# A graph attention layer in split fp32: z = M'x as seven half-size block products instead of four full chunks, in 15 of 16 groups

### What is the reference?

```python
output = einsum('bni,io->bno', x, weight)
q = einsum('bni,io->bno', x, wq)
k = einsum('bni,io->bno', x, wk)
alpha = einsum('bno,bmo->bnm', q, k)
alpha = maximum(alpha, 0.0) * (adj != 0)
alpha = softmax(alpha, axis=1)
y = x + einsum('bnm,bmo->bno', alpha, output)
return (y - mean(y)) / sqrt(var(y) + 1e-5)      # over the last axis
```

### Which lines change?

z is a product of two 512 x 512 matrices. For all groups but the first it is now made from 256 x 256 blocks by a scheme of seven block products (one level of the Strassen-Winograd scheme) in place of eight. Four sums of blocks of M are made once (`add_m`), by VectorE; four sums of blocks of x-transposed are made in each group by GpSimd (`add_t`), one group ahead, and split into high and low by ScalarE and GpSimd (`t_part`). On TensorE a block product is 12 matmuls of 256 columns. Products 1, 6, 7 and 4 accumulate in one PSUM bank one on top of another, with copies to SBUF in between (`keep`); VectorE adds the rest (`add_up`). Two of the low parts of z move from VectorE to GpSimd (`added_part`).

VectorE's turn of x moves from between the parts of z to behind the softmax (`rest`), a group further ahead. The residual sum is now made in place in `x_sb`, and `y` is gone; the sync engine's order of loads and stores changes with it. Steps 0, 1 and 2 are written out, with orders of their own. wk is turned into `parts` instead of `tileT`, and tile 0 of the first group is loaded and turned earlier. In the last group, v tile 0 is made in three chunks ahead of the logits and one behind (before: two and two), and three of the four chunks of the first half of the last v tile are made ahead of the attended tiles (before: all four behind attended tile 1).

```diff
+        Z_ORDER = (1, 2, 6, 5, 7, 4, 3)
+        T_ORDER = (1, 0, 2, 3)
+        A11, A21, A12, A22 = range(4)
+        LEFT = {1: A11, 2: A12, 4: A22, 5: 4, 6: 5, 7: 6, 3: 7}
+        RIGHT_SUM = {5: 0, 6: 1, 7: 2, 4: 3}
+        Z_BANK = {1: 0, 6: 0, 7: 0, 4: 0, 2: 1, 5: 2, 3: 2}
+        V_BANK = (1, 0, 2, 3)
+        FIRST_V_BANK = (0, 1, 2, 3)
...
+            step(1, 0, 1, second=True)
+            step(2, 1, 0, third=True)
+            step(3, 1, 1)
+            with engine.Fori(0, (G - 6) // 2) as i:
+                step(2 * i + 4, i + 2, 0)
+                step(2 * i + 5, i + 2, 1)
+            step(G - 2, (G - 2) // 2, 0)
             step(G - 1, (G - 1) // 2, 1, last=True)
...
+            for g in range(G - 1):
+                if g + 3 < G - 1:
+                    load_turned(g + 3)
+                store(g)
+                if g + 2 < G:
+                    load_rows(g + 2)
...
+            def right(k, slot, kk, t):
+                if k in RIGHT_SUM:
+                    return t_split[:, RIGHT_SUM[k], kk, t, :]
+                c = kk if k == 1 else H + kk
+                n = 1 if k == 3 else 0
+                return xT[:, slot, c, t, n * W:(n + 1) * W]
+            def z_product(g, slot, k):
+                if k in RIGHT_SUM:
+                    pe.wait_ge(t_low, 4 * (g - 1) + T_ORDER.index(RIGHT_SUM[k]) + 1)
+                for j in range(H):
+                    mm = split_product(product[Z_BANK[k]][:, j * W:(j + 1) * W],
+                                       lambda c, s: m_split[:, LEFT[k], c, s, j * P:(j + 1) * P],
+                                       lambda c, s: right(k, slot, c, s), chunks=range(H), starts=k in (1, 2, 5) and j == 0,
+                                       last=H - 1, goes_on=True)
+                mm.then_inc(z_done, 1)
...
+            def step(g, half, slot, first=False, second=False, third=False, last=False):
+                if first:
+                    first_step()
+                    return
+                pe.wait_ge(turned_low, halves_before(g) + 2)
+                pe.wait_ge(v_low, R if second else R * g - R + 2)
+                z_product(g, slot, 1)
+                z_product(g, slot, 2)
+                if second:
+                    pe.wait_ge(m_sums_low, H)
+                pe.wait_ge(z_kept, 3 * (g - 1) + 1)
+                z_product(g, slot, 6)
+                pe.wait_ge(v_low, R * g - R + 3)
+                z_product(g, slot, 5)
+                pe.wait_ge(z_kept, 3 * (g - 1) + 2)
+                z_product(g, slot, 7)
+                for r in (0, 1):
+                    attend(g - 1, r)
+                pe.wait_ge(z_kept, 3 * (g - 1) + 3)
+                z_product(g, slot, 4)
+                for r in (2, 3):
+                    attend(g - 1, r)
+                pe.wait_ge(z_added, 3 * (g - 1) + 2)
+                z_product(g, slot, 3)
                 if last:
                     end_of(g, slot)
                     return
-                for r in range(1 if first else R):
-                    pe.wait_ge(z_low, C * g + r + 1)
-                    v_tile(slot, r)
-                    if r == 0:
-                        logits_of(g, slot)
-                if first:
-                    pe.wait_ge(v_low, R)
+                pe.wait_ge(z_added, 3 * (g - 1) + 1)
+                v_tile(slot, 0)
+                logits_of(g, slot)
+                v_tile(slot, 1)
+                v_tile(slot, 2)
+                v_tile(slot, 3)
...
             def end_of(g, slot):
-                pe.wait_ge(z_low, C * g + 1)
-                for h in range(2):
-                    mm = split_product(product[0][:], lambda c, s: xT[:, slot, c, s, 0:P],
-                                       lambda c, s: w_split[:, c, s, :], chunks=range(h * H, (h + 1) * H))
-                    if h == 0:
+                pe.wait_ge(z_added, 3 * (g - 1) + 1)
+                for chunks in (range(0, 3), range(3, C)):
+                    mm = split_product(product[V_BANK[0]][:], lambda c, s: xT[:, slot, c, s, 0:P],
+                                       lambda c, s: w_split[:, c, s, :], chunks=chunks)
+                    if chunks[0] == 0:
                         logits_of(g, slot)
                 mm.then_inc(v_ready, 1)
                 for r in range(1, END):
                     v_tile(slot, r)
+                v_end_half(0, range(0, 3))
                 attend_end(0, 1)
                 attend_end(1, 2)
-                v_end_half(0)
+                v_end_half(0, range(3, C))
                 attend_end(2, 3)
                 v_end_half(1)
...
+            def keep(g, i, k):
+                act.wait_ge(z_done, z_place(k, g))
+                nc.scalar.copy(parts[:, i], product[0][:]).then_inc(z_kept, 1)
+            def added_part(g, i, J, n):
+                act.wait_ge(z_added, 3 * (g - 1) + i + 1)
+                nc.scalar.copy(z_block(HIGH, J, n), two_rows(parts[:, 3 + i])).then_inc(z_high, 1)
+            def z21_part(g):
+                act.wait_ge(z_done, z_place(4, g))
+                nc.scalar.copy(z_block(HIGH, 1, 0), two_rows(product[0][:])).then_inc(z_high, 1)
+            def first_z_part(i):
+                act.wait_ge(first_z_ready, i + 1)
+                nc.scalar.copy(zT[:, i, HIGH, :], product[i][:]).then_inc(first_z_high, 1)
+            def t_part(g, i):
+                act.wait_ge(t_added, 4 * (g - 1) + i + 1)
+                nc.scalar.copy(t_split[:, i, :, HIGH, :], t_raw[:, i]).then_inc(t_high, 1)
...
+                    else:
+                        keep(g, 0, 1)
+                        if not last:
+                            turn_part(0)
+                            turn_part(1)
+                        keep(g, 1, 6)
+                        added_part(g, 0, 0, 0)
+                        keep(g, 2, 7)
+                        added_part(g, 1, 1, 1)
+                        z21_part(g)
+                        if not last:
+                            t_parts(T_ORDER[0:2])
+                        added_part(g, 2, 0, 1)
+                        if not last:
+                            t_parts(T_ORDER[2:4])
                     act.wait_ge(out_ready, R * g)
                     v_part(g, 0)
+                    if second:
+                        t_parts(T_ORDER[0:2])
+                    else:
+                        normalise(g - 1, 1 - slot)
                     if not last:
                         v_part(g, 1)
-                else:
-                    v_part(g, FIRST_TILES[3], 3)
+                    if second:
...
+            def add_m(k):
+                near, far, sums = parts[:, k], m_banks[H + k], m_sums[k]
+                dve.wait_ge(m_kept, k + 1)
+                dve.wait_ge(m_ready, H + k + 1)
+                dve.wait_ge(wk_low, C)
+                nc.vector.tensor_tensor(sums[:, 0], near[:, W:D], far[:, W:D], ALU.add).then_inc(m_added, 1)
+                nc.vector.tensor_tensor(sums[:, 2], near[:, 0:W], near[:, W:D], ALU.subtract).then_inc(m_added, 1)
+                dve.wait_ge(m_added, 4 * k + 1)
+                nc.vector.tensor_tensor(sums[:, 1], sums[:, 0], near[:, 0:W], ALU.subtract).then_inc(m_added, 1)
+                dve.wait_ge(m_added, 4 * k + 3)
+                nc.vector.tensor_tensor(sums[:, 3], far[:, 0:W], sums[:, 1], ALU.subtract).then_inc(m_added, 1)
+            def m_sums_part(k):
+                dve.wait_ge(m_sums_high, k + 1)
+                nc.vector.tensor_tensor(m_split[:, 4:8, k, LOW, :], m_sums[k], m_split[:, 4:8, k, HIGH, :].bitcast(F32),
+                                        ALU.subtract).then_inc(m_sums_low, 1)
+            def add_up(g, i, k, kept):
+                dve.wait_ge(z_done, z_place(k, g))
+                dve.wait_ge(z_kept, 3 * (g - 1) + kept + 1)
+                nc.vector.tensor_tensor(parts[:, 3 + i], product[Z_BANK[k]][:], parts[:, kept],
+                                        ALU.add).then_inc(z_added, 1)
+            def z21_part(g):
+                dve.wait_ge(z_high, C * (g - 1) + 3)
+                nc.vector.tensor_tensor(z_block(LOW, 1, 0), two_rows(product[0][:]), z_block(HIGH, 1, 0).bitcast(F32),
+                                        ALU.subtract).then_inc(z_low, 1)
+            def z12_part(g):
+                dve.wait_ge(z_high, C * (g - 1) + 4)
+                nc.vector.tensor_tensor(z_block(LOW, 0, 1), two_rows(parts[:, 5]), z_block(HIGH, 0, 1).bitcast(F32),
+                                        ALU.subtract).then_inc(z_low, 1)
...
+            def turn_half(g, h, first=False):
+                dve.wait_ge(x_quads_loaded, 16 * C * (g + 1))
                 if first:
-                    v_part(g, FIRST_TILES[3], 3)
+                    dve.wait_ge(tile_low, R)
                 else:
-                    v_part(g, 0)
+                    dve.wait_ge(t_added, 4 * g)
+                turn(halves_before(g + 1) + h, h, x_quads[:], first)
+            def rest(g, last):
                 fold_and_mask(g)
                 subtract_max(g)
```

(166 more changed lines are left out.)

292 lines of the change are left out of this document (168 added, 124 removed).

### What does the profiler show before the change?

The page is one execution under the profiler, slowest core; times in us unless marked ns, Lnnn a source line. Parts: engine busy times, 40 slices in busy tenths (PEclk is TensorE's granted clock), DMA queues, the critical chain, the costliest instruction groups (busy, mean ns, idle before and its releaser), DMA issues.

```text
span 482.9 us, 6645 instructions
## 1 busy us (share of the span) xinstructions
PE 472.2 (98%) x2335; PEld 399.3 (83%) x2335; DVE 300.9 (62%) x572; ACT 182.1 (38%) x291; POOL 104.6 (22%) x116
## 2 busy tenths in 40 slices
PE   7999999999999999999999999999999999999994
PEld 5888788888888888888888888888888888888884
DVE  4665856657565665756567575656757565675656
ACT  4433343333433334343433434343343434334142
POOL 1103230503113050311305031130503113050013
PEclk9999999999999999999999999999999999999998
DMA  9997119081451808145190814609082450905022
GB/s 208 229 182 189 64 50 213 0 221 41 124 137 50 211 0 192 69 125 135 38 222 0 204 57 116 145 37 223 0 185 76 118 143 25 235 0 174 0 89 87
DMA packets 70873, 55.70 MB, mean 115 GB/s; under 512 B 18640, under 2 KB 53456, under 8 KB 70864
## 3 DMA queue, kind: packets, MB, share of 16 engines
q1 hardware_dynamic: 70416, 55.19, 45.6%
q10 hardware_dynamic: 448, 0.39, 0.3%
HBM read 38.80 MB, written 16.78 MB: 115 GB/s over the span
## 4 chain that ended last, share of the span: by engine, by line
PE 94%; DVE 2%; DMA 1%; ACT 1%; SPq 1%; issue 1%; POOL 0%; POOLq 0%; DVEq 0%; ACTq 0%
PE product L250 70%; PE raw_logits L269 9%; PE attended L303 9%; PE raw_logits L271 3%; PE raw_logits L250 1%; PE attended L250 1%; DMA x_quads<-in_x 1%; SPq L159 0%; DVE zT L529 0%; PE attended L288 0%; SPq L163 0%; DVE blocks L647 0%; DVE logits L616 0%; DVE halfT L517 0%; DVE zT L551 0%
## 5 line engine op out<-in xcount | busy, mean ns | idle before, releaser
L250 PE MATMUL product<-w_split,xT 128*128 128x512 f32 (+1 forms) x780 | 182.1, 388 | 1.7 <-DVE xT L524 1.4
L250 PE MATMUL product<-xT,m_split 128*128 128x512 f32 x768 | 181.7, 389 | 0.0
L250 PEld LDWEIGHTS product<-w_split,xT 128*128 128x128 f32 x780 | 143.7, 188 | 31.7 <-DVE xT L524 1.8
L250 PEld LDWEIGHTS product<-xT,m_split 128*128 128x128 f32 x768 | 144.1, 188 | 29.9
L775 POOL TENSOR_TENSOR xT<-halfT,xT 128x1024 fp32r<-128x1024 f32 x30 | 72.1, 2405 | 301.4 <-ACT xT L400 301.4
L551 DVE TENSOR_TENSOR v<-product,v 128x512 fp32r<-128x512 f32 x63 | 43.4, 689 | 89.6 <-ACT v L428 89.1
L424 ACT CAST zT<-product 128x512 fp32r<-128x512 f32 x64 | 37.6, 589 | 134.2 <-PE product L250 134.1
L551 DVE TENSOR_TENSOR zT<-product,zT 128x512 fp32r<-128x512 f32 x64 | 43.6, 681 | 59.0 <-ACT zT L424 58.9
L435 ACT ACTIVATE y<-y,shift,rstd 128x512 f32<-128x512 f32 x63 | 46.5, 805 | 47.1 <-POOL shift L793 47.1
L428 ACT CAST v<-product 128x512 fp32r<-128x512 f32 x63 | 36.7, 584 | 67.3 <-PE product L250 67.3
L269 PE MATMUL raw_logits<-xT,zT 128*128 128x256 f32 x256 | 60.1, 332 | 0.1
(11 more groups left out here) (64 smaller groups left out, 183.0 us busy)
## 6 DMA issues: line engine op xcount, KB each, us to landing
x_sb<-in_x SPq DMA_DIRECT2D x16, 1024.0 KB, 8.7
x_quads<-in_x SPq DMA_DIRECT2D x60, 256.0 KB, 6.3
out<-y SPq DMA_DIRECT2D x15, 1024.0 KB, 5.4
adj_sb<-in_adj SPq DMA_DIRECT2D x8, 256.0 KB, 4.4
y<-in_L_gnn_wk SPq DMA_DIRECT2D x16, 64.0 KB, 4.2
y<-in_L_gnn_wq SPq DMA_DIRECT2D x2, 512.0 KB, 5.1
out<-y SPq DMA_DIRECT2D x4, 256.0 KB, 2.0
x_sb<-in_L_gnn_weight SPq DMA_DIRECT2D x6, 128.0 KB, 4.4
```

What stands on the lines that cost most here:

```text
L250: mm = nc.tensor.matmul(bank, stationary(c, s), moving(c, t), start=(c == 0 and s == t), stop=(c == C - 1 and s == LOW))
```

### How long did it take before?

| what | value |
|---|---|
| time, median of 3 | 485.03 us (484.88 to 487.13) |
| profiled execution | 484.91 us, span 482.9 us, granted clock 0.997 |
| TensorE matmul busy | 472.2 us (98%), 2335 matmuls |
| VectorE, ScalarE, GpSimd busy | 300.9 us (62%), 182.1 us (38%), 104.6 us (22%) |
| busy in 262.40 to 290.00 us | VectorE 16.98, ScalarE 10.76, GpSimd 6.42 us |
| chain that ended last | TensorE 94%, VectorE 2%, the rest 4% |
| ScalarE copy or VectorE subtraction of 128x512 | 0.59 us; 0.68 us |
| VectorE turn of half a group, 128x1024 | 1.23 us |
| GpSimd's scale and shift: var_eps starts, normalisation starts | 234.30 us, 236.18 us |
| logits of one group to logits of the next, first matmul | 235.06 us, 263.3 us |

### What happened to the run time?

Change in run time: -1.5%.

The kernel after takes 477.81 us (median of 4, 477.49 to 478.48), the kernel before 484.95 us beside it: ratio 0.9845, 95% interval 0.9814 to 0.9875. That is 7.1 us less where 10.0 were forecast; the predicted 475.0 us is missed by 2.8 us, and the time lies in the range of 471.5 to 481.5 us. The profiled span fell from 482.9 to 475.9 us.

What follows compares the result with a forecast made beforehand. TensorE, busy 98% of the span, was taken to bound the kernel. Saving 12.0 us on z gives 473.0 us; 1 us for ring waits and 1 us for the start make 475.0 us, range 471.5 to 481.5.

Steps and rivals of the forecast that it cites:

- The step that carried the sum: z on TensorE: 84 matmuls of 256 columns at 0.120 us cost 10.08 us, 0.80 us less a group.
- The words on the weight load: z's matmuls on TensorE: the weight load eats a third of what the smaller column count would bring.
- The ring: Waits through GpSimd, ScalarE and VectorE in each group: near 27 us with hand-overs; 1 us given for TensorE's waits.
- The strongest case against: Steady groups: ring runs to 28.6 us, TensorE waits 1.2 us a group, 491 us in all; slower given 0.07.
- the start: Before the loop settles: sums of M and first x, made just before they are needed, cost 1 us.
- The end: Last group: three chunks moved ahead delay the attended tiles by 1.08 us, much of it absorbed.
- a bare saving of 12.0 us: z on TensorE in 15 of 16 groups: 0.80 us less each, on the path, giving 473.0 us.

### Why was the prediction right, and which of its terms were mis-sized?

**The step that carried the sum was right: 84 matmuls of 256 columns cost 0.120 us each and z saves 0.8 us a group.** This is the main cause of the 7.1 us. In a steady group z takes 10.05 us for 10.88, the group 27.50 for 28.24, with TensorE busy for all of it. Groups 4 to 14 give 8.14 us and z of the last group 0.77. Two runs show that it is TensorE's work that counts there: with GpSimd's added operations cut to 8 of 256 columns the steady group stays at 27.50 us, and the kernel before with its z matmuls cut into halves, equal columns and twice the matmuls, takes 0.70 us a group more. Seven eighths of the columns alone would have brought an eighth of 10.88 us, 1.36 a group; 0.8 came, since the number of matmuls rose from 48 to 84.

The Trainium skill, in "TensorE: Matmul & The Clock Gate", section "Back-to-back issue gap", gives for an isolated warm matmul of N columns N/2.4 + 2.5 ns, which is 109 ns at 256 columns and 216 at 512. Here it is 120 and 227 ns at a granted clock of 1.00, the level of 2.4 GHz: between these two lengths the slope agrees, and the fixed part is about 13 ns in these fp32r products. The sustained 131 ns at 512 columns that the section has beside it is not what this trace shows.

**The words on the weight load were not shown.** The prediction said that the weight load eats a third of what fewer columns would bring. By its own numbers it is four tenths, 0.56 of 1.36 us, and that the load is what eats it stays open. The two lengths fit a fixed price of 13 ns for each matmul (0.227 - 512/2400 and 0.120 - 256/2400 us) as well. A third length speaks against so simple a rule. In the logits of the kernel after, matmuls of 256 and of 128 columns take turns, each with a weight load:

```profile
260.88 0.34 PE L347 MATMUL raw_logits<-xT,zT 128*128 128x256 f32 x1
...
264.12 0.34 PE L347 MATMUL raw_logits<-xT,zT 128*128 128x256 f32 x1
```

Between these two starts lie 14 pairs, 0.231 us each, where the fixed price would give 0.186. So something that doesn't shrink with the columns holds the short matmuls at about 0.115 us on average. The weight load may be it, and 0.120 us at 256 columns lies close to it. No run parted the load from another fixed price.

**The ring was sized right, its cost in a steady group was not.** The prediction saw a ring of waits through GpSimd, ScalarE and VectorE, where a group can't be shorter than one lap, at near 27 us and gave 1 us for waits of TensorE in the steady groups. With eleven of TensorE's matmuls left out of each group, the chain of waits went round that ring and one lap took 26.94 us. TensorE's 27.50 us is longer by about 0.5, so the steady groups lose nothing. That the sum came so close is in part luck: GpSimd's low parts and sums took 15.4 us of the lap where 14.4 were counted, the way from the normalisations to the turn of x 4.4 for 3.5, and turn and cast 2.4 for 4, hand-overs included. The strongest case against, a ring of 28.6 us and 491 us in all, failed at that number.

**Groups 1 to 3 were the term that was mis-sized: 1 us was given for the start, with the sums of M and of the first x in mind, and 3.0 us are lost there.** Measured against the 0.74 us that each should have gained, group 1 lost 0.84 us, group 2 0.41 and group 3 1.75. With GpSimd's added work tiny (8 of 256 columns) 3.2 us came back in just these groups. In group 1 the attended tiles waited for the blocks: VectorE's mask, subtraction and product of the softmax took 1.34, 0.95 and 1.54 us, while GpSimd made the sums of x and their low parts; with GpSimd's added work tiny they took 0.42 each, and the wait of 1.35 us was gone. The prediction counted each engine's busy time and not that the two hold each other up. In groups 2 and 3 two things made GpSimd's queue begin 6.25 us behind the first z matmul, in steady groups 3.4 us: VectorE's turn of x, which came late because the softmax operations ahead of it were held up in the same way, and in that one step ScalarE's order, which puts its copy of product 6 ahead of the turned x. With a ring of 26.94 us in groups of 27.50, 2.9 us of lateness can't be made up in a lap, and TensorE pays; with both causes removed the queue still began 0.56 us late, and TensorE paid nothing. With group 1's GpSimd work tiny the two groups took 57.32 us, with ScalarE's order changed 56.67, with both 55.00, after 57.16. An earlier theory, GpSimd's work in group 1 as the sole cause, fell on the first of these.

**The end was called mostly absorbed and cost 0.8 us, for another reason than named.** The prediction feared that the three chunks ahead delay the attended tiles by 1.08 us. With them put back behind, the attended tiles started just as late (13.29 us after v tile 0 for 13.30) and the end came 0.37 us later. What holds the tiles is the softmax: its logits come behind three chunks of v instead of two, and its exponential stands behind the four normalisations on ScalarE, which the change put between v tile 0 and the exponential. With half of these out of its way the exponential started 1.33 us sooner and the attended tiles 1.31, but the end only 0.29 us, or 0.66 against the kernel with the chunks alone put back, since that run had them back too. The 0.5 us that were left there are a wait of the second attended tile for the low part of v, whose high part stands behind the last normalisation on ScalarE. So what the runs show of the loss lies in ScalarE's order in the last group. What the third chunk ahead of the logits adds wasn't tested by itself, and no run brought all of the 0.8 us back.

**Small terms.** The attended tiles between shorter matmuls take 1.39 us a pair instead of 1.36, some 0.9 us over the whole. The start was 0.32 us later, which says nothing: in the profiled executions of this kernel and of seven others with nearly the same start, group 1's z began between 47.9 and 50.1 us.

In sum: the prediction took 2 us off a bare saving of 12.0 us, and 5 came off: about 0.9 for the attended tiles, 3.0 for groups 1 to 3, 0.8 for the end and 0.3 for the start. That leaves 7.0 us, the difference of the spans.

### What carries over to other kernels?

Count matmuls as well as columns: a scheme with fewer products pays by its columns only what the price of each extra, shorter matmul leaves, and here that was 0.8 of 1.36 us a group. When work is moved to idle engines, write down the ring of waits through them as well as their busy shares, and take its slack against the bottleneck (here about 0.5 of 27.5 us): it decides what a late start costs and what the next cut on the bottleneck can still bring. Steps that are written out by hand at the start are the places to look for the rest, since a steady loop with little slack hands their lateness on.

### What did the runs show of the hardware that had not been expected?

VectorE and GpSimd hold each other up, and for most operations it goes by where VectorE's operands lie. The mask operation, both inputs in SBUF, took 1132 ns on average beside GpSimd's work and 426 ns with that work tiny; the low part of v, one input in PSUM and one in SBUF, took 681 ns in both, and the turn of x 1221 and 1220. GpSimd lost less: its low parts of the sums of x took 1440 ns, the low parts of z of the same size 1300. In group 1 of the kernel after the softmax's product and GpSimd's sum of x overlap:

```profile
54.31 1.29 POOL L1095 TENSOR_TENSOR t_raw<-halfT,t_raw 128x512 f32<-128x512 f32 x1
54.34 1.54 DVE L873 TENSOR_TENSOR probs<-logits,inverse 128x256 f32<-128x256 f32 x1
```

VectorE's operation, 0.42 us by itself, ends at 55.88, 0.28 us after GpSimd's. So at most 0.14 us of it went on beside GpSimd's 1.29: it stood still for nearly all of that time rather than going on more slowly. The Trainium skill states this in "SBUF — State Buffer", section "Who interferes with whom": a VectorE instruction with two SBUF inputs contends with a GpSimd instruction that reads SBUF, one with at most one SBUF input outside the two-port modes does not. This case's traces agree, by the 1132 and 426 ns and by the 681 ns that stay.

One SBUF input alone doesn't make an operation safe. The comparison of the adjacency matrix with zero (tensor_scalar, one input) took 781 ns on average in the loop beside GpSimd's work and 274 with that work tiny, and where it began just behind a GpSimd operation of about 2.4 us it lasted nearly as long. The trace doesn't show in which mode VectorE ran it.

```profile
138.50 4.83 POOL L1054 TENSOR_TENSOR xT<-halfT,xT 128x1024 fp32r<-128x1024 f32 x2 [6.98 <-ACT xT L508]
138.76 2.29 DVE L840 TENSOR_SCALAR linked<-adj_sb 128x256 f32 x1
```
